# A three-layer graph convolution and a slice-attention block: rows projected before they are summed, and the layers' products split into high and low parts

## The chip, the cores and the metric

The kernel runs on one core of a Trainium2 chip, as one launch. The metric is the device time of that launch in microseconds (us). Smaller is better. The engines are TensorE (PE, with its weight loads as PEld), VectorE (DVE), ScalarE (ACT), GpSimd (POOL) and SyncE (SP), which here only issues DMAs.

## What is computed

```python
x = x + gnn(layernorm(x))             # x: (50000, 256) float32
x = x + ffn(layernorm(x)[None])[0]
# gnn, three times, W: 256 x 256, val from the degrees of the edges
h = x @ W
msg = val[:, None] * h[col]
x = relu(segment_sum(msg, row, num_segments=50000) + b)
# ffn: 8 heads of 64 channels, 64 slices
fx = x @ W_fx + b_fx ; xm = x @ W_x + b_x
w  = softmax((xm @ W_slice + b_slice) / temp)       # per row and head, 64 wide
tok = einsum(fx, w) / (sum over rows of w + 1e-5)   # a small attention follows
out = einsum(attention(tok), w) @ W_out + b_out
```

There are 25000 random edges, in pairs, and 50000 loops of a node on itself. `val` is `dinv[row] * cinv[col]`, so that a row of the sum is `dinv` of the row times the sum of the neighbours' rows, each already multiplied by its `cinv`.

## The kernel before

50000 rows are 391 tiles of 128 rows (NT). A tile of 256 features is 128 KB. The program is a row of stages with a barrier of all engines between them: weights and constants; a sweep over 588 columns of edges that gives each target row its slot (a slot is a place in the tile's list of neighbours' rows); the roots of the degrees; `layer_norm_pass`, which writes normalised rows times `cinv` to the first feature table; three times `layer`, twice plain and once "fused"; `slices`, the small attention; and `spread_back`, which mixes the slices back into the rows.

Inside a stage each engine has a loop of its own over the tiles, and `at(t, d, op)` in it means: in iteration t, do op for tile t + d. The order of the work on an engine is exactly the order of these lines; semaphores tie the engines together. `steps(...)` unrolls four iterations into one body of a hardware loop (8 or 16 where `buffers` says so).

A tile of a graph layer, before: SP loads its own rows (`load_own`), GpSimd gathers the rows of its neighbours into `others` with an indirect DMA (L1248; a fourth as often it first copies a group of row numbers, L1238). PE transposes the tile's own rows, scaled by `selfs`, into PSUM (L1278) and adds neighbours times a one-hot matrix `pick` (L1282). The result is the transposed sum. ACT copies it to SBUF (L1461), PE multiplies it with W (L1297, float32), DVE multiplies by `dinv` and adds the bias (L1356), ACT does the relu and multiplies by `cinv` (L1469), SP stores. The DVE also makes `pick` (L1348) and scales the own rows (L1163).

The fused layer does the sum in the same way, but its product with W is made of three products of float32r parts, `split_product` (L971 to L973: high times high, high times low, low times high; the low part is the difference, made by DVE in L1393). Then, for each tile: residual (L1369), statistics (L1374, L1378), GpSimd makes the inverse deviation with two tiny operations (L1222, L1224), DVE normalises (L1385), PE turns the tile (L1305), ACT and DVE copy its high and low part (L1477, L1400), PE makes the logits with `split_product` (512 wide), DVE adds their bias (L1407) and takes the maximum of each head (L1412), ACT does eight exponentials of 64 columns with their sums (L1486), DVE inverts the sums (L1417) and divides (L1426), which gives the slice weights `w`. PE adds `w` times the normalised rows to the tokens, which stay in PSUM (L1322: four products 256 wide), and GpSimd adds `w` to a running sum (L1231).

In the fused layer DVE's iteration t is: `with_bias(t+2)`, `add_bias(t)`, `maximum(t)`, `residual(t+2)`, `statistics(t+2)`, `turned_low(t+1)`, `mean_and_variance(t+2)`, `invert_sums(t-1)`, `pick_others(t+5)`, `sums_low(t+4)`, `divide(t-1)`, `normalise(t+2)`. ACT's is: `copy_turned(t+1)`, `copy_sums(t+4)`, `scale_own(t+5)`, `exponentials(t)`. GpSimd's is: `gather(t+6)`, `deviation(t+2)`, `add_weights(t-1)`.

## Time and profile before

| | us |
|---|---|
| median of 3 runs | 5668.38 (5663.7 to 5672.41) |
| the profiled execution, own time | 5662.2 |
| its span | 5660.4 |

| stage, from the timeline | us from the span's start |
|---|---|
| weights, edges, slots | 0 to 832 |
| inverse degrees | 832 to 1276 |
| `layer_norm_pass` | 1276 to 1586 |
| the two plain layers | 1596 to 2884 |
| the fused layer | 2893 to 4873 |
| `slices` | 4873 to 4932 |
| `spread_back` | 4932 to 5660 |

Over the span PE is busy 87%, DVE 80%, ACT 54%, GpSimd 56%. A profile's durations overlap: the next instruction of an engine begins before the one ahead of it is done, so what an operation costs its engine is the distance from its start to the next start, and that is read from a timeline. What the next stage waits for is the last engine of the stage before it; a share of busy time over the whole span mixes stages with different limits.

### The profile page before, as it was taken

What the parts mean: (1) busy time and instruction counts of PE and PEld (TensorE: products, weight loads), DVE (VectorE), ACT (ScalarE), POOL (GpSimd) and SP (SyncE); (2) the same over time, 40 slices, a digit from 0 to 9 for tenths busy, and PEclk for the clock granted to TensorE, in tenths of its full rate; (3) what the DMA queues carried; (4) which work ended last, traced back from release to release, by engine and by line L of the source; (5) the groups of instructions that cost most, each with busy time, mean ns of one, the idle gap of its engine ahead of it and who ended that gap; (6) DMA issues with size and microseconds to landing.
All of it is one profiled execution on the core that took longest, in us unless ns stands there. A gap on an engine that the chain in (4) does not pass through costs nothing. (4 is left out here: it accounts for less than half of the span.)

```text
span 5660.4 us, 153854 instructions
## 1 busy us (share of the span) xinstructions
PE 4941.6 (87%) x30148; PEld 3923.9 (69%) x30148; DVE 4554.1 (80%) x13641; ACT 3036.3 (54%) x10957; POOL 3182.6 (56%) x5235
## 2 busy tenths in 40 slices
PE   5999977760069998999989999999999999799999
PEld 2444432220058887888878888888888888599999
DVE  5999986659966665666679999999999999577777
ACT  3777753330034444444458887778777777333333
POOL 3666658874466665666657776667666766200000
PEclk9999989995589999999999999999999999799999
DMA  0000002219966665767744444444444444288888
GB/s 26 0 0 0 0 18 59 60 45 326 332 207 204 202 204 175 206 203 203 204 152 155 154 154 139 142 138 152 138 138 138 144 139 138 85 285 287 285 286 270
DMA packets 787874, 875.93 MB, mean 155 GB/s; under 512 B 102664, under 2 KB 655649, under 8 KB 787828
## 3 DMA queue, kind: packets, MB, share of 16 engines
q1 hardware_dynamic: 679908, 747.01, 41.6%
q0 software_dynamic: 56304, 77.18, 5.5%
q10 hardware_dynamic: 51616, 51.26, 2.6%
q8 instruction: 14, 0.23, 0.0%
q14 instruction: 32, 0.26, 0.0%
HBM read 592.86 MB, written 358.90 MB: 168 GB/s over the span
## 5 line engine op out<-in xcount | busy, mean ns | idle before, releaser
L1248 POOL DMA_INDIRECT others<-features,row x1173 | 1213.4, 1034 | 775.9 <-POOL row L1238 483.7
L1486 ACT ACTIVATE ex<-lg,nmx 128x64 f32<-128x64 f32 x3128 | 1039.2, 336 | 1.4 <-DVE nmx L1412 1.4
L1278 PE MATMUL ps_sum<-ident,scaled_own 128*128 128x128 f32 x2346 | 656.9, 280 | 378.7 <-DVE scaled_own L1163 361.6
L1282 PE MATMUL ps_sum<-pick,others 128*128 128x128 f32 x4692 | 857.0, 278 | 10.7 <-DMA others<-features,row 10.7
L1356 DVE SCALAR_TENSOR_TENSOR z<-ps_out,dinv,gb_sb 128x256 f32<-128x256 f32 x1173 | 564.6, 481 | 369.9 <-PE ps_out L1297 360.0
L1297 PE MATMUL ps_out<-gw_sb,sumT_all 128*128 128x256 f32 x3128 | 806.3, 380 | 0.0
L1282 PEld LDWEIGHTS ps_sum<-pick,others 128*128 128x128 f32 x4692 | 722.4, 194 | 35.6 <-DMA others<-features,row 11.6
L1469 ACT ACTIVATE y<-z,cinv 128x256 f32<-128x256 f32 x782 | 397.3, 508 | 649.3 <-DVE z L1356 643.1
L1322 PE MATMUL ps_tok<-xn,w 128*128 128x256 f32 x3128 | 739.3, 379 | 1.5 <-DVE w L1426 1.5
L1278 PEld LDWEIGHTS ps_sum<-ident,scaled_own 128*128 128x128 f32 x2346 | 333.0, 142 | 510.6 <-DVE scaled_own L1163 449.2
L1322 PEld LDWEIGHTS ps_tok<-xn,w 128*128 128x128 f32 x3128 | 591.4, 190 | 95.9 <-DVE w L1426 2.3
L1486 ACT ACTIVATION_READ_ACCUMULATOR ex<-lg,nmx 128x1 f32 x3128 | 594.0, 190 | 0.0
L1231 POOL TENSOR_TENSOR weight_sum<-weight_sum,w 128x512 f32<-128x512 f32 x391 | 526.1, 1345 | 89.8 <-DVE w L1426 89.8
L1297 PEld LDWEIGHTS ps_out<-gw_sb,sumT_all 128*128 128x128 f32 x3128 | 536.0, 191 | 41.0 <-ACT sumT_all L1461 0.5
L1732 ACT ACTIVATE o_wT_high<-o_psT 128x512 fp32r<-128x512 f32 x391 | 233.5, 597 | 505.1 <-PE o_psT L1709 505.1
L1461 ACT ACTIVATE sumT_all<-ps_sum 128x256 f32<-128x256 f32 x782 | 286.0, 366 | 358.6 <-PE ps_sum L1282 358.1
L971 PE MATMUL o_ps<-mix_high,o_wT_high 128*128 128x256 f32 x1564 | 470.7, 301 | 0.0
L447 ACT ACTIVATE other_hot<-tile_hot,other 128x391 f16<-128x391 f16 x588 | 365.8, 622 | 175.9 <-DVE tile_hot L538 175.9
L972 PE MATMUL o_ps<-mix_low,o_wT_high 128*128 128x256 f32 x1564 | 437.4, 280 | 0.0
L973 PE MATMUL o_ps<-mix_high,o_wT_low 128*128 128x256 f32 x1564 | 437.0, 279 | 0.0
L1744 DVE TENSOR_TENSOR o_wT_low<-o_psT,o_wT_high 128x512 fp32r<-128x512 f32 x391 | 270.4, 692 | 194.1 <-ACT o_wT_high L1732 194.1
L426 POOL TENSOR_SCALAR lane_hot<-iota,lane_col 128x128 f16<-128x128 f32 x588 | 353.7, 602 | 119.2 <-POOL lane_col L424 119.2
(266 smaller groups left out, 12709.5 us busy)
## 6 DMA issues: line engine op xcount, KB each, us to landing
own<-features SPq DMA_DIRECT2D x1173, 128.0 KB
features<-y SPq DMA_DIRECT2D x782, 128.0 KB
slice_weights<-w SPq DMA_DIRECT2D x391, 256.0 KB, 2.1
o_w<-slice_weights SPq DMA_DIRECT2D x195, 512.0 KB
x_rows<-y SPq DMA_DIRECT2D x391, 128.0 KB
xres<-in_x SPq DMA_DIRECT2D x390, 128.0 KB
o_x<-x_rows SPq DMA_DIRECT2D x195, 256.0 KB
out<-o_o SPq DMA_DIRECT2D x195, 256.0 KB
```

The costliest lines, as they stand in the source:

```text
L971: nc.tensor.matmul(out, high, right[0], start=start, stop=False)
L972: nc.tensor.matmul(out, high, right[1], start=False, stop=False)
L973: return nc.tensor.matmul(out, low, right[0], start=False, stop=stop)
L1231: nc.gpsimd.tensor_tensor(ws[0:n, :], ws[0:n, :], w[0:n, t.slot(B), :], ALU.add).then_inc(wsum_done, 1)
L1248: nc.gpsimd.indirect_dma_start(out=others[b][:], out_offset=None, in_=source[0:NT * P, :], in_offset=bass.IndirectOffsetOnAxis(ap=row[:, r ...
L1278: nc.tensor.matmul(ps_sum[b][:, part], scaled_own[:, q, part], ident[:], is_transpose=True, start=True, stop=False)
L1282: last = nc.tensor.matmul(ps_sum[b][:, part], others[o][:, part], pick[:, q, :], start=False, stop=True)
L1297: last = nc.tensor.matmul(ps_out[b], turned_sums[0], k["w"][:, f, :], start=first, stop=final)
L1322: last = nc.tensor.matmul(ps_tok[i // 2][:, i % 2, :], w[0:n, t.slot(B), i * P:(i + 1) * P], xn[0:n, t.slot(B), :], start=first and i % 2 ...
L1356: V.scalar_tensor_tensor(z[:, b, :], ps_out[b], dinv[:, bass.ds(t.n, 1)], k["b"], ALU.mult, ALU.add).then_inc(z_done, 1)
L1469: nc.scalar.activation(y[:, q, :], z[:, b, :], ACT.Relu, scale=k["cinv"][:, bass.ds(t.n, 1)]).then_inc(y_done, 1)
L1486: nc.scalar.activation(ex[:, b, part], lg[:, b, part], ACT.Exp, bias=nmx[:, b, h:h + 1], accum_out=tot[:, b, h:h + 1]).then_inc(exp_done, 1)
```

## The change

Each row is multiplied with W before the rows are summed, since the sum of rows times W is the sum of the products. So the first product moves into the pass that normalises the input (`project_first`), each plain layer sums the products, adds its bias, does the relu and multiplies with the *next* layer's W (`graph_layer`), and the last layer only sums (`last_layer`). In `graph_layer` that product is now made of high and low float32r parts (`split_product`); in `project_first` it is float32. `dinv` is multiplied into `pick` and into the scale of the own rows, for which one more array is kept (`slot_dinv`). In the last layer the sum isn't turned: one product 256 wide with `pick` as the weights, and the own rows are added by DVE from SBUF. Biases are put into PSUM by a product of their own (`bias_pick`). The exponentials and the maximum read the logits in PSUM, of which there are two buffers. `normalise` is ACT's, from a factor and a shift that DVE makes (`shift_of_mean`). The tokens are two products 512 wide in place of four 256 wide, and `slices` takes them so. Row numbers are copied four at a time in the last layer too.

Left out below: declarations, semaphores, and the small edits of the setup, of `slices` and of the degree stage (there `keep_values`, a copy of four values after each group of four tiles, and a few single operations).

```diff
-def layer_norm_pass(nc, x, to, NT, LAST, D, minus_half, eps, cinv, sb, sem):
+def project_first(nc, x, to, k, sb, ps, sem):
...
+            @block.tensor
+            def _(pe):
+                def turn(t, p):
+                    pe.wait_ge(xn_done, t.n + 1)
...
+                    for j in range(in_pair(t, p)):
+                        for f in range(FC):
+                            part = slice(f * P, (f + 1) * P)
+                            last = nc.tensor.transpose(ps_T[p][:, j, part], xn[:, t.slot(B), 2 * p + j, part],
+                                                       k["ident"][:])
+                    last.then_inc(turned, 1)
+
+                def project(t, p):
+                    pe.wait_ge(turned_copied, t.n * PAIRS + (p + 1))
...
+                    for j in range(in_pair(t, p)):
+                        for f in range(FC):
+                            last = nc.tensor.matmul(ps_out[p][:, j, :], xnT[:, p, j, f * P:(f + 1) * P],
+                                                    k["w"][:, f, :], start=(f == 0), stop=(f == FC - 1))
+                    last.then_inc(outs_done, 1)
+                for t in steps(pe, -1, NG, B, end=NG, ahead=1):
+                    for p in range(PAIRS):
+                        at(t, 1, lambda u: turn(u, p))
+                        at(t, 0, lambda u: project(u, p))
...
+                for t in steps(act, -1, NG + 1, B, end=NG, behind=1, ahead=1):
+                    for p in range(PAIRS):
+                        if p == 1:
+                            at(t, -1, store)
+                        at(t, 1, lambda u: copy_turned(u, p))
+                        at(t, 0, lambda u: scale_out(u, p))
...
+def graph_layer(nc, l, k, sb, ps, sem):
...
+                def aggregate(t):
...
+                    if t.reused(B):
+                        pe.wait_ge(relu_done, t.plus(1 - B).n)
+                    for f in range(FC):
+                        part = slice(f * P, (f + 1) * P)
+                        nc.tensor.matmul(ps_sum[q][:, part], scaled_own[:, q, part], ident[:], is_transpose=True,
+                                         start=True, stop=False)
+                        if f == 0:
+                            pe.wait_ge(others_in[o], t.uses(G) * 16 + 16)
+                        last = nc.tensor.matmul(ps_sum[q][:, part], others[o][:, part], pick[:, q, :],
+                                                start=False, stop=True)
+                    last.then_inc(sums, 1)
+
+                def project(t):
+                    b, q = t.slot(2), t.slot(B)
+                    pe.wait_ge(low_done, t.n + 1)
...
+                        last = split_product(nc, ps_out[b], [part[:, q, f * P:(f + 1) * P] for part in hT_parts],
+                                             [part[:, f, :] for part in k["w_parts"]], f == 0, f == FC - 1)
...
+                for t in steps(pe, -2, NT, G, end=NT, ahead=2, buffers=G):
+                    at(t, 2, aggregate)
+                    at(t, 0, project)
...
+                for t in steps(dve, -3, NT, B, end=NT, ahead=3):
+                    at(t, 3, pick_others)
+                    at(t, 1, low_part)
+                    at(t, 3, scale_own)
+                    at(t, 0, scale_out)
...
+def last_layer(nc, k, sb, ps, sem):
...
-                        for t in steps(pool, -6, NT + 1, B, end=NT, behind=1, ahead=6):
-                            at(t, 6, gather)
-                            at(t, 2, deviation)
-                            at(t, -1, add_weights)
...
+                    for t in steps(pool, -10, NT + 1, RING, end=NT, behind=1, ahead=10, buffers=RING):
+                        at(t, 3, deviation)
+                        at(t, 10, gather)
+                        at(t, -1, add_weights)
...
+                    nc.tensor.matmul(ps_sum[b], k["bias_pick"][:], k["gb_parts"][:], start=True, stop=False)
                     pe.wait_ge(picks, t.n + 1)
+                    pe.wait_ge(others_in[o], t.uses(G) * 16 + 16)
+                    nc.tensor.matmul(ps_sum[b], pick[:, q, :], others[o][:], start=False, stop=True).then_inc(sums, 1)
...
+                for t in steps(pe, -4, NT + 1, G, end=NT, behind=1, ahead=4, buffers=G):
+                    at(t, 1, turn)
+                    at(t, 4, aggregate)
+                    at(t, -1, tokens)
+                    at(t, 1, logits)
...
+                    V.scalar_tensor_tensor(pick[:, b, :], iota[:, :P], k["slot_node"][:, bass.ds(t.n, 1)],
+                                           k["slot_dinv"][:, bass.ds(t.n, 1)].to_broadcast([P, P]), ALU.is_equal,
+                                           ALU.mult).then_inc(picks, 1)
+
+                def add_own(t):
+                    b, q = t.slot(2), t.slot(B)
+                    dve.wait_ge(own_in[q], t.uses(B) * 16 + 16)
+                    dve.wait_ge(sums, t.n + 1)
+                    V.scalar_tensor_tensor(z[:, b, :], own[:, q, :], k["own_scale"][:, bass.ds(t.n, 1)], ps_sum[b],
+                                           ALU.mult, ALU.add).then_inc(z_done, 1)
...
+                def shift_of_mean(t):
+                    b = t.slot(2)
                     dve.wait_ge(rstd_done, t.n + 1)
...
+                    V.scalar_tensor_tensor(shift[:, b, :], mv[:, b, 0:1], -1.0, rstd[:, b, :], ALU.mult,
+                                           ALU.mult).then_inc(shift_done, 1)
...
+                    V.tensor_reduce(nmx[:, b, :], heads(ps_log[b]), AX.X, ALU.max, negate=True).then_inc(max_done, 1)
...
+                for t in steps(dve, -5, NT, B, end=NT, ahead=5):
+                    at(t, 0, maximum)
+                    at(t, 1, turned_low)
+                    at(t, 2, shift_of_mean)
+                    at(t, 3, add_own)
+                    at(t, 5, pick_others)
+                    at(t, 3, residual)
+                    at(t, 3, statistics)
+                    at(t, 3, mean_and_variance)
+                    at(t, 0, invert_sums)
+                    at(t, 0, divide)
...
+                def normalise(t):
+                    b, q = t.slot(2), t.slot(B)
+                    act.wait_ge(shift_done, t.n + 1)
+                    if t.reused(B):
+                        act.wait_ge(tokens_done, t.plus(1 - B).n)
+                    nc.scalar.activation(xn[:, q, :], y[:, q, :], ACT.Identity, bias=shift[:, b, :],
+                                         scale=rstd[:, b, :]).then_inc(xn_done, 1)
...
+                        nc.scalar.activation(ex[:, b, part], ps_log[b][:, part], ACT.Exp, bias=nmx[:, b, h:h + 1],
                                              accum_out=tot[:, b, h:h + 1]).then_inc(exp_done, 1)
...
+                for t in steps(act, -2, NT, B, end=NT, ahead=2):
+                    at(t, 1, copy_turned)
+                    at(t, 2, normalise)
+                    at(t, 0, exponentials)
```

## Rows read from the trace of the kernel before

**Rows 1.** Windows: core 0: us, PE, PEld, DVE, ACT, POOL busy, PEclk, DMA share, GB/s.

```profile
1276.00:1586.00 310.00, 0.00 (x0) 0.00 (x0) 290.41 (x1173) 0.00 (x0) 149.31 (x294) 0.50 1.01 328
...
1900.00:2100.00 200.00, 197.12 (x1242) 167.10 (x1241) 132.81 (x372) 96.62 (x248) 131.42 (x155) 1.00 0.69 203
```

**Rows 2.** Instructions of line L1426 (`divide`): ns min/median/max, first and last start.

```profile
L1426 DVE TENSOR_TENSOR w<-ex,rtot x391: 679/682/715, 2916.6 to 4872.1; 128x512 f32<-128x512 f32 x196
```

**Rows 3.** Timeline, fused layer, PE: start, us, engine, line, operation, records.

```profile
4005.80 1.89 PE L1322 MATMUL ps_tok<-xn,w 128*128 128x256 f32 x8
...
4007.53 0.38 PE L1305 MATMUL ps_T<-ident,xn 128*128 128x128 f32 x2
...
4007.75 0.27 PE L1278 MATMUL ps_sum<-ident,scaled_own 128*128 128x128 f32 x1
...
4008.33 0.36 PE L971 MATMUL ps_out<-gw_last_high,sumT_high 128*128 128x256 f32 x1
...
4009.12 0.39 PE L971 MATMUL ps_log<-wlog_high,xnT_high 128*128 128x512 f32 x1
```

**Rows 4.** Timeline, second plain layer, GpSimd.

```profile
2509.32 1.00 POOL L1248 DMA_INDIRECT others<-features,row  x1 [0.60 <-issue]
...
2511.47 1.02 POOL L1248 DMA_INDIRECT others<-features,row  x1 [0.87 <-POOL row L1238]
2512.80 0.99 POOL L1248 DMA_INDIRECT others<-features,row  x1 [0.30 <-issue]
2514.10 1.00 POOL L1248 DMA_INDIRECT others<-features,row  x1 [0.30 <-issue]
```

**Rows 5.** Timeline, last tile of the fused layer, where nothing else is in the way.

```profile
4869.04 0.35 ACT L1486 ACTIVATE ex<-lg,nmx 128x64 f32<-128x64 f32 x1 [0.99 <-DVE nmx L1412]
...
4871.83 0.20 DVE L1417 RECIPROCAL rtot<-tot 128x8 f32<-128x8 f32 x1 [1.99 <-ACT ex L1486]
4872.06 0.69 DVE L1426 TENSOR_TENSOR w<-ex,rtot 128x512 f32<-128x512 f32 x1
```

**Rows 6.** Timeline, fused layer near its end, DVE and GpSimd.

```profile
4850.05 0.68 DVE L1426 TENSOR_TENSOR w<-ex,rtot 128x512 f32<-128x512 f32 x1
...
4850.65 0.41 DVE L1385 TENSOR_SCALAR xn<-y,mv,rstd 128x256 f32<-128x256 f32 x1
...
4852.10 0.69 DVE L1412 TENSOR_REDUCE nmx<-lg 128x8 f32<-128x512 f32 x1
...
4852.71 0.42 DVE L1369 SCALAR_TENSOR_TENSOR y<-z,xres 128x256 f32<-128x256 f32 x1
...
4853.74 0.42 DVE L1400 TENSOR_TENSOR xnT_low<-ps_T,xnT_high 128x256 fp32r<-128x256 f32 x1 [0.15 <-ACT xnT_high L1477]
...
4854.08 0.17 DVE L1378 BATCH_NORM_AGGREGATE mv<-stats 128x2 f32<-128x6 f32 x1
...
4854.33 0.19 POOL L1222 TENSOR_TENSOR ve<-mv,eps 128x1 f32<-128x1 f32 x1 [2.14 <-DVE mv L1378]
```

**Rows 7.** Groups by line and shape, ACT: busy us, mean ns, idle before.

```profile
L1732 ACT ACTIVATE o_wT_high<-o_psT 128x512 fp32r<-128x512 f32 x391 | 233.5, 597 | 505.1 <-PE o_psT L1709 505.1
...
L1490 ACT ACTIVATE scaled_own<-own,selfs 128x256 f32<-128x256 f32 x391 | 195.6, 500 | 9.7 <-DMA own<-features 9.7
...
L1461 ACT ACTIVATE sumT_high<-ps_sum 128x256 fp32r<-128x256 f32 x391 | 150.4, 385 | 134.3 <-PE ps_sum L1282 134.0 <-issue 0.3
...
L1631 ACT ACTIVATE s_score<-s_score 64x512 f32<-64x512 f32 x1 | 0.6, 629 | 42.7 <-DVE s_score L1613 42.7
```

**Rows 8.** Timeline, fused layer, ACT: a scaling of 256 columns, then the exponentials.

```profile
4003.13 0.50 ACT L1490 ACTIVATE scaled_own<-own,selfs 128x256 f32<-128x256 f32 x1
...
4003.53 0.34 ACT L1486 ACTIVATE ex<-lg,nmx 128x64 f32<-128x64 f32 x1
```

**Rows 9.** Timeline, fused layer: GpSimd's running sum and DVE's `normalise`.

```profile
4000.02 1.26 POOL L1231 TENSOR_TENSOR weight_sum<-weight_sum,w 128x512 f32<-128x512 f32 x1
...
4000.08 1.37 DVE L1385 TENSOR_SCALAR xn<-y,mv,rstd 128x256 f32<-128x256 f32 x1 [0.47 <-POOL rstd L1224]
```

More of the change, by code:

```diff
@@ L274, in gnn_ffn @@
                 ]
-                LOADS = 16 * (len(pairs) + 1)
+                LOADS = 16 * (len(pairs) + 1 + LAYERS)
                 @block.sync
@@ L280, in _ @@
                         sp.dma_start(to, frm).then_inc(loaded, 16)
-                    with nc.allow_non_contiguous_dma("one small vector, once"):
+                    with nc.allow_non_contiguous_dma("small vectors, once"):
+                        for l in range(LAYERS):
+                            sp.dma_start(gbT[:, l, :], gb[l].rearrange("(f p) -> p f", p=P)).then_inc(loaded, 16)
                         sp.dma_start(bx_sb[:], b_x.rearrange("(h c) -> c h", c=C)).then_inc(loaded, 16)
@@ L877, in layer_norm_pass @@
         eps_t = sb("ln_eps", [P, T], c=c)
+        ps_T = [ps(f"ln_psT{i}", [P, 2, D], c) for i in range(PAIRS)]
+        ps_out = [ps(f"ln_ps_out{i}", [P, 2, D], c) for i in range(PAIRS)]
         cleared = sem("ln_cleared", c)
@@ L905, in _ @@
                             sp.dma_start(xin[0:n, b, j, :], x[r0:r0 + n, :]).then_inc(x_in[b], 16)
+                for t in steps(sp, 0, NG, B):
+                    load(t)
             @block.gpsimd
@@ L952, in _, with copy_turned @@
             @block.scalar
             def _(act):
-                for t in steps(act, 0, NG, B):
-                    b = t.slot(B)
-                    act.wait_ge(y_done, t.n + 1)
+                def copy_turned(t, p):
+                    act.wait_ge(turned, t.n * PAIRS + (p + 1))
+                    if t.reused(1):
+                        act.wait_ge(outs_done, t.plus(-1).n * PAIRS + (p + 1))
+                    m = in_pair(t, p)
+                    nc.scalar.activation(xnT[:, p, 0:m, :], ps_T[p][:, 0:m, :], ACT.Copy).then_inc(turned_copied, 1)
@@ new lines, in scale_out @@
+                def scale_out(t, p):
+                    b = t.slot(B)
+                    act.wait_ge(outs_done, t.n * PAIRS + (p + 1))
+                    if t.reused(B):
+                        act.wait_ge(y_out[b], t.uses(B) * 16)
+                    for j in range(in_pair(t, p)):
+                        n = t.n * T + (2 * p + j)
+                        last = nc.scalar.activation(y[:, b, 2 * p + j, :], ps_out[p][:, j, :], ACT.Copy,
+                                                    scale=cinv[:, bass.ds(n, 1)])
+                    last.then_inc(y_done, 1)
@@ L1095, in layer @@
         pick = sb("pick", [P, B, P], c=c)
-        sumT = [sb(f"sumT_{part}", [P, 2, D], FP32R if fused else FP32, c)
-                for part in (("high", "low") if fused else ("all",))]
-        z = sb("z", [P, 2, D], c=c)
+        hT = sb("hT", [P, B, D], c=c)
+        hT_parts = [sb(f"hT_{part}", [P, B, D], FP32R, c) for part in ("high", "low")]
         y = sb("y", [P, B, D], c=c)
-        ps_sum = [ps(f"ps_sum{l}_{i}", [P, D], c=c) for i in range(2)]
+        ps_sum = [ps(f"ps_sum{l}_{i}", [P, D], c=c) for i in range(B)]
         ps_out = [ps(f"ps_out{l}_{i}", [P, D], c=c) for i in range(2)]
@@ L1300, in turn @@
-                def turn(t):
-                    pe.wait_ge(xn_done, t.n + 1)
-                    if t.reused(1):
-                        pe.wait_ge(turned_rest, t.n)
-                    for f in range(FC):
-                        last = nc.tensor.transpose(ps_T[:, f * P:(f + 1) * P], xn[:, t.slot(B), f * P:(f + 1) * P], ident[:])
+                        last = nc.tensor.transpose(ps_T[b][:, part], xn[:, t.slot(B), part], ident[:])
                     last.then_inc(turned, 1)
                 def logits(t):
+                    b = t.slot(2)
@@ L1454, in _ @@
+                for f in range(FC):
+                    last = V.tensor_copy(token_sum[:, f, :], ps_tok[f])
+                last.then_inc(saved, 1)
+                dve.wait_ge(saved, 1)
             @block.scalar
             def _(act):
-                def copy_sums(t):
-                    b = t.slot(2)
-                    act.wait_ge(sums, t.n + 1)
-                    if t.reused(2):
-                        act.wait_ge(outs_done, t.plus(-1).n)
-                    nc.scalar.activation(sumT[0][:, b, :], ps_sum[b], ACT.Copy).then_inc(sums_copied, 1)
```

594 lines of the change are left out of this document (317 added, 277 removed).

## The prediction, made before the changed kernel ran

> **What bounds the kernel now.** I read the tenths of busy time in slices first, only to cut the span into its stages, and then each stage by itself, since each has another limit. In the normalising pass PE and ACT do nothing at all: in 310 us DVE is busy 290.41, the DMA engines are full (share 1.01, 328 GB/s), and PE's granted clock is 0.50, its lower level of 1.2 GHz, because it is idle [rows 1]. That is 310 / 391 = 0.79 us a tile. In the plain layers PE is the busiest engine: 197.12 of 200 us, with 1242 records at ten a tile, so 124.2 tiles and 1.61 us a tile, at full clock [rows 1]. In the fused layer the divisions, one a tile, start 2916.6 to 4872.1, 391 of them: 1955.5 / 390 = 5.014 us a tile [rows 2]. There DVE is the limit: its twelve operations have no gaps to speak of, and one of them is stretched from outside. `normalise` takes 0.41 us alone [rows 6] and 1.37 us when GpSimd's running sum began just before it [rows 9].
>
> So I look at four places: the normalising pass, the plain layers, the fused layer, and the small stages.
>
> **The normalising pass gets PE work.** For each tile two transposes of 128 columns and two float32 products of 256 columns. Eight records of 256 columns, which are four float32 products, take PE from 4005.80 to 4007.53, so 1.73 us and 0.43 for one; two transposes take from 4007.53 to 4007.75, so 0.22 [rows 3]. A tile costs PE 0.22 + 2 x 0.4325 = 1.085 us, and 391 tiles 424 us. That is more than the 0.79 us of DVE and DMA, so these are now hidden and PE is the bound. Of ACT's new copies and scalings I expect nothing on the path: per pair one copy of 512 columns out of PSUM (0.60) and two of 256 (up to 0.50 each), at most 1.6 us, with an issue of the store, against PE's 2.17 us a pair (all three durations: [rows 7]). With 3 us for a longer way through the first group: 424 + 3 - 310 = +117 us. The ends: +110 (no fill, a little overlap) and +130 (PE also waits between pairs). PE would have its full clock, as in every stage of the trace in which it works without pause [rows 1].
>
> **The plain layers lose float32 work and meet GpSimd.** Summing and split product together are exactly what the fused layer does now: from 4007.75 (first transpose of the sum) to 4009.12 (first record behind the product) are 1.37 us [rows 3], against 1.61 now. But PE isn't alone. A gather costs GpSimd 1.30 us from start to start (2512.80 to 2514.10), and every fourth, with its copy of row numbers, 2.15 us (2509.32 to 2511.47) [rows 4]. Four tiles take at least 3 x 1.30 + 2.15 = 6.05 us, 1.51 a tile. Nothing of this is changed. So the tile falls from 1.61 not to 1.37 but to 1.51 at best; I take 1.53, as two loops so close jostle each other. DVE has four operations of some 0.2 to 0.4 us from start to start and stays below, and so does ACT. 782 tiles x (1.53 - 1.61) = -63 us. The ends: -80 (1.51), and 0, where PE still waits for something at the old pace (own rows that come late, or DVE's order of four operations).
>
> **The fused layer: much work goes, but a ring is closed.** DVE loses the bias of the logits, the low part of the sum and `normalise`, and the stretch by GpSimd with it; it gains a tiny shift. PE loses the product with W and a part of the sum. Each engine alone would then be well under 5 us. What decides is the new order. In DVE's iteration t the maximum of tile t comes first and the division of tile *the same* t last (before, it was tile t-1's). ACT's iteration is `copy_turned(t+1)`, `normalise(t+2)`, `exponentials(t)`, and its `normalise(t+2)` waits for DVE's `shift_of_mean(t+2)`, third in DVE's iteration t. So every tile walks round one ring, and nothing of the next tile's ring can begin before it is closed:
>
> - maximum to `turned_low`: 0.61 (4852.10 to 4852.71 [rows 6])
> - `turned_low` to the shift: 0.34 (4853.74 to 4854.08 [rows 6])
> - the shift, and over to ACT: a tiny operation's start to the start on the other engine, 0.25 (4854.08 to 4854.33 [rows 6])
> - `normalise` to the first exponential: 0.40 with one pointer operand [rows 8]; it has two now. One pointer, with the source in SBUF instead of PSUM, made 500 out of 385 ns [rows 7]; most of that again for the second: 0.48 to 0.51, I take 0.48
> - eight exponentials to the reciprocal: 2.79 (4869.04 to 4871.83 [rows 5]). They now read PSUM. The nearest rows for that are 597 ns from PSUM and 629 ns from SBUF, both 512 columns without a pointer [rows 7]: 0.03 less for each, 0.25 in all, if it counts from start to start. So 2.54 to 2.79, I take the middle, 2.67
> - reciprocal to division: 0.23 (4871.83 to 4872.06 [rows 5])
> - division to the next maximum: 0.60 (4850.05 to 4850.65 [rows 6])
>
> The sum is 0.61 + 0.34 + 0.25 + 0.48 + 2.67 + 0.23 + 0.60 = 5.18 us, between 5.05 and 5.33. With a little for the loop's own branch, which now lies on the ring of two engines, I take 5.19: 391 x (5.19 - 5.014) = +69 us, with +14 and +125 as ends. All the other work of DVE (own rows, pick, residual, statistics: under 2 us) is hidden while ACT does its 3.2 us, and PE, with some 4.3 us by the rates of [rows 3], too. If that cover were gone it would cost the difference between its 4.3 and the ring, which is nothing. On SP's queue the loads go out seven tiles ahead, so the store of `w` in front of them delays nobody.
>
> **Small stages.** In the setup some nine more DVE operations of up to 0.7 us (a division of 512 columns takes 0.69 [rows 5]) lie on the path, and in the degree stage three at its end; the copies of four values fall where DVE waits anyway. `slices` loses eight transposes, two copies and a scaling and gets a longer sum. I put them against each other at 0, within 10 us either way.
>
> **The sum.** 5662.2 (the profiled execution's own time; the median of the runs is 6 us higher, and I leave that out) + 117 - 63 + 69 + 0 = 5785 us, 2.1% more than the median before. A measurement of this kernel can tell about 0.2% from no change.
>
> **The rivals.**
>
> *GpSimd holds the shift (slower still).* In the new order GpSimd's running sum is no longer started by the division just before but comes after `deviation(t+3)` and the gather. By the ring's times the statistics of t+3 are done 2.9 us into DVE's iteration, deviation and gather take until about 5.3, and the running sum, 1.26 us [rows 9], lies then at 0.2 to 1.5 of the next iteration; the shift is due at 0.95. If such an operation can hold the shift as it held `normalise` [rows 9], the ring grows by 0.55 us in three tiles of four (with a copy of row numbers it comes later): 391 x 0.41 = +160, so 5945 us. For it: the 0.96 us that `normalise` lost. Against it: that was a tensor-scalar operation of 256 columns, and the shift is of another kind, with two inputs of one column; no row shows that kind beside the running sum. The Trainium skill, SBUF — State Buffer, section Who interferes with whom, says that a Vector instruction with two SBUF inputs contends with a GpSimd instruction that reads SBUF, whichever starts second being blocked until the other is done; it has nothing to say on how short the input is. The shift has two SBUF inputs, so by that rule the rival holds; the trace of before has no such pair at that place, so I give it 0.30.
>
> *The ring doesn't bind (faster).* If the exponentials could start without `normalise` and the shift ahead of them, or the next maximum before the division, PE's 4.3 us would decide: 391 x (4.3 - 5.014) = -279, and 5662 + 117 - 63 - 279 = 5437 us. It beats the kernel before from the point where the fused tile falls under 4.88 us, that is by 0.31 less than my ring. For it: all four engines' own work is under 4.5 us. Against it: both orders are written out in the code. I give it 0.07, partly for a ring that is that much shorter than its rows.
>
> *The plain layers gain nothing.* Own rows or DVE's order keep 1.61: 5848 us. 0.08.
>
> *ACT's tables.* `normalise` uses Identity beside Exp. Copy beside Exp makes no table load in the trace, Identity isn't in it; if it needed another table, two loads a tile would come, of a length that the setup's loads have, over 1 us each: above 6500 us. The Trainium skill, ScalarE: Activation LUTs, section Table sets, has identity in every set, which speaks against it. 0.01.
>
> *It doesn't do what it says:* that the three-pass product shortens the plain layers is already half denied above, since GpSimd takes most of it; it is in the forecast.
>
> **How the numbers follow.** The forecast has 0.54 (5700 to 5850), the held shift 0.30 (5850 to 6000), the plain layers without gain 0.08, faster 0.07, tables 0.01. The range 5690 to 5960 leaves out the fast case, the tables and the upper tail of the held shift. Faster by over 0.2%: 0.08; within 0.2%: 0.03; slower: 0.89.
>
> **What would show it.** Right: in the first pass PE busy throughout and 1.08 us a tile; in the plain layers 1.5 us and GpSimd with gaps of no more than 0.3 us; in the last layer DVE idle over 1 us a tile before the reciprocal, with ACT's exponentials as the releaser, and ACT idle before `normalise`, with the shift as the releaser. The held shift would show as a tiny operation of up to 1 us beside the running sum. Wrong: DVE or ACT without gaps in the last layer, or PE at the lower clock in the first pass.

## The result: slower by 11.4%, far past the forecast

The changed kernel takes 6310.18 us (median of 4 runs, 6309.02 to 6312.31) against 5666.46 us (5663.70 to 5672.41): 1.1135 times the time of the kernel before, 95% interval 1.1116 to 1.1154. The forecast was 5785 us, with a range of 5690 to 5960. The sign was right, the size was not. The profiled execution has a span of 6307.3 us, against 5660.4.

Where the time went is read from four marks. A tile's `y` is the last operation of a tile in the plain layers (ACT's before, DVE's now), `w` is the division. First the row of the kernel before, then four of the kernel after; the columns are ns min/median/max, first and last start in us.

```profile
L1469 ACT ACTIVATE y<-z,cinv x782: 507/508/513, 1605.0 to 2882.7; 128x256 f32<-128x256 f32 x196
```

```profile
L1015 PEld LDWEIGHTS ln_psT<-ident,ln_xn x782: 139/141/230, 1285.2 to 1709.0; 128*128 128x128 f32 x196
...
L1025 PE MATMUL ln_ps_out<-gw_sb,ln_xnT x1564: 379/379/634, 1289.2 to 1713.3; 128*128 128x256 f32 x196
...
L1336 DVE TENSOR_SCALAR y<-ps_out,cinv x782: 465/484/486, 1737.9 to 3011.6; 128x256 f32<-128x256 f32 x196
...
L1638 DVE TENSOR_TENSOR w<-ex,rtot x391: 691/693/2580, 3046.5 to 5511.4; 128x512 f32<-128x512 f32 x196
```

| stretch | before, us | after, us | difference | forecast |
|---|---|---|---|---|
| start to the first `y` | 1605.0 | 1737.9 | +132.9 | +117 |
| first to last `y` (plain layers) | 1277.7 | 1273.7 | -4.0 | -63 |
| last `y` to the last division (last layer) | 1989.4 | 2499.8 | +510.4 | +69 |
| the rest | 788.3 | 795.9 | +7.6 | 0 |

The divisions of the last layer now start (5511.4 - 3046.5) / 390 = 6.32 us apart, against 5.014 [rows 2]. The maximum of their duration, 2580 ns beside a median of 693, is the first hint: the same instruction took at most 715 ns before [rows 2].

The windows of the kernel after, one for each stage, answer to [rows 1]; same columns.

```profile
1300.00:1600.00 300.00, 300.00 (x1664) 264.66 (x1663) 217.41 (x850) 184.40 (x417) 87.67 (x142) 1.00 0.79 246
2000.00:2300.00 300.00, 280.26 (x2240) 260.01 (x2239) 253.15 (x745) 194.57 (x561) 213.97 (x234) 1.00 0.70 204
...
4000.00:4400.00 400.00, 307.59 (x1008) 185.09 (x1007) 298.24 (x633) 207.96 (x1142) 197.74 (x267) 0.91 0.35 113
```

In the first pass PE is busy all the time at six records a tile: 300 x 6 / 1664 = 1.082 us a tile, 1.085 in the forecast. In a plain layer it has twelve records a tile, so 2240 / 12 = 186.7 tiles in 300 us, 1.607 us a tile: as before. In the last layer nobody is full, neither PE (0.77) nor DVE (0.75), ACT has 0.52, and the DMA share is 0.35. Where no engine is full, I look for an order that binds.

The timeline of the last layer, DVE and GpSimd with ACT's first and last link, over two tiles of the kernel after:

```profile
4496.12 0.20 DVE L1629 RECIPROCAL rtot<-tot 128x8 f32<-128x8 f32 x1 [1.13 <-ACT ex L1681]
4496.15 1.06 POOL L1504 DMA_INDIRECT others<-features,row  x1 [0.25 <-issue]
4496.52 2.55 DVE L1638 TENSOR_TENSOR w<-ex,rtot 128x512 f32<-128x512 f32 x1 [0.20 <-DVE rtot L1629]
4497.24 1.27 POOL L1495 TENSOR_TENSOR weight_sum<-weight_sum,w 128x512 f32<-128x512 f32 x1
4498.99 0.68 DVE L1624 TENSOR_REDUCE nmx<-ps_log 128x8 f32<-128x512 f32 x1
4499.60 0.41 DVE L1619 TENSOR_TENSOR xnT_low<-ps_T,xnT_high 128x256 fp32r<-128x256 f32 x1
4499.93 0.14 DVE L1611 SCALAR_TENSOR_TENSOR shift<-mv,rstd 128x1 f32<-128x1 f32 x1
...
4500.10 0.60 ACT L1671 ACTIVATE xn<-y,shift,rstd 128x256 f32<-128x256 f32 x1 [3.71 <-DVE shift L1611]
...
4500.61 0.29 ACT L1681 ACTIVATE ex<-ps_log,nmx 128x64 f32<-128x64 f32 x1
...
4503.10 0.20 DVE L1629 RECIPROCAL rtot<-tot 128x8 f32<-128x8 f32 x1 [1.13 <-ACT ex L1681]
4503.34 0.69 DVE L1638 TENSOR_TENSOR w<-ex,rtot 128x512 f32<-128x512 f32 x1
...
4505.04 1.28 POOL L1495 TENSOR_TENSOR weight_sum<-weight_sum,w 128x512 f32<-128x512 f32 x1
4505.31 1.04 DVE L1611 SCALAR_TENSOR_TENSOR shift<-mv,rstd 128x1 f32<-128x1 f32 x1
```

The ring of the forecast is all there, and where nothing disturbs it, its terms are right within 0.2 us: 0.61 from the maximum to the low part, 0.33 on to the shift, 0.17 over to ACT, 0.51 to the first exponential, 2.49 to the reciprocal, 0.24 to the division. What the forecast did not have is the division of 2.55 us, which ends only when GpSimd's running sum is over, and in the next tile the shift of one column that takes 1.04 us beside the next running sum. On the mean of the window from 3500 to 4900 us the division takes 1478 ns (691 at the least) and the shift 581 (142 at the least). The running sum hits one of the two in nearly every tile: from 3500 to 4700 us, 83 of 190 divisions and 103 of 189 shifts are held.

### The profile page after: what moved, and what is told of

It reads as the page before. It is cut to its first block and busy times, and to the rows that moved or that the text cites. A ratio compares the mean times of both kernels' runs of the same rounds, so it can differ in the third digit from the quotient of the medians.

```text
span 6307.3 us, 151770 instructions
## 1 busy us (share of the span) xinstructions
PE 5331.5 (85%) x29350; PEld 3836.9 (61%) x29350; DVE 4795.5 (76%) x13746; ACT 3293.2 (52%) x11935; POOL 3071.2 (49%) x4846
## 5 line engine op out<-in xcount | busy, mean ns | idle before, releaser
L1555 PE MATMUL ps_tok<-w,xn 128*128 128x512 f32 x1564 | 899.0, 704 | 586.0 <-DVE w L1638 586.0
L1681 ACT ACTIVATE ex<-ps_log,nmx 128x64 f32<-128x64 f32 x3128 | 926.6, 318 | 2.9 <-DVE nmx L1624 2.9
L1555 PEld LDWEIGHTS ps_tok<-w,xn 128*128 128x128 f32 x1564 | 294.7, 206 | 943.8 <-DVE w L1638 723.2
L1361 ACT ACTIVATE hT<-ps_sum,gbT 128x128 f32<-128x128 f32 x1564 | 490.0, 365 | 455.2 <-PE ps_sum L1292 324.7
L1681 ACT ACTIVATION_READ_ACCUMULATOR ex<-ps_log,nmx 128x1 f32 x3128 | 665.3, 213 | 0.0
L1638 DVE TENSOR_TENSOR w<-ex,rtot 128x512 f32<-128x512 f32 x391 | 573.1, 1466 | 46.1 <-DVE rtot L1629 39.2
L1336 DVE TENSOR_SCALAR y<-ps_out,cinv 128x256 f32<-128x256 f32 x782 | 378.3, 484 | 192.0 <-PE ps_out L1078 180.6
L1076 PE MATMUL ps_out<-gw_high,hT_high 128*128 128x256 f32 x1564 | 505.1, 323 | 0.4 <-DVE hT_low L1343 0.4
L1078 PE MATMUL ps_out<-gw_high,hT_low 128*128 128x256 f32 x1564 | 440.8, 282 | 0.0
L1077 PE MATMUL ps_out<-gw_low,hT_high 128*128 128x256 f32 x1564 | 440.2, 281 | 0.0
```

The costliest lines, as they stand in the source:

```text
L1076: nc.tensor.matmul(out, high, right[0], start=start, stop=False)
L1077: nc.tensor.matmul(out, high, right[1], start=False, stop=False)
L1078: return nc.tensor.matmul(out, low, right[0], start=False, stop=stop)
L1361: last = nc.scalar.activation(hT[:, q, part], ps_sum[q][:, part], ACT.Relu, bias=k["bT"][:, f:f + 1])
L1555: last = nc.tensor.matmul(ps_tok[f], xn[0:n, q, f * P:(f + 1) * P], w[0:n, q, :], start=first, stop=final, skip_group_check=True)
L1638: V.tensor_tensor(heads(w[:, q, :]), heads(ex[:, b, :]), rtot[:, b, :].unsqueeze(2).to_broadcast([P, H, C]), ALU.mult).then_inc(w_done, 1)
```

## The experiments

The theory after this reading: GpSimd's running sum holds DVE operations whose inputs lie in SBUF, and since all of DVE's order lies on the ring, each hold lengthens it. The rivals: the gather holds DVE; or the ring is longer by itself, or PE, whose granted clock is 0.91 in that window, sets the pace. "us a tile" below is the distance of the divisions. The kernel before ran between 5547 and 5695 us in the comparisons of these runs, and what makes it vary isn't shown, so the intervals of some ratios are a per cent wide to either side. The changed kernels repeat within 0.3%, and the stages that an edit leaves alone agree from run to run (the first `y` starts at 1737.1 to 1740.0 us in all but `half_product`). So I compare them with each other.

**The running sum taken away.**

```diff
-nc.gpsimd.tensor_tensor(ws[0:n, :], ws[0:n, :], w[0:n, t.slot(B), :], ALU.add)
+nc.gpsimd.tensor_tensor(ws[0:n, 0:1], ws[0:n, 0:1], w[0:n, t.slot(B), 0:1], ALU.add)
```

> The changed kernel with GpSimd's running sum of the slice weights cut to one column of 512 (the other 511 are left out, so the output is not the reference's). The last layer takes 6.32 us a tile in the changed kernel. Theory: 0.78 us of it is the division and 0.44 us the shift, both held by this one GpSimd operation; without it the ring of the two engines remains, 0.61 + 0.33 + 0.17 + 0.51 + 2.49 + 0.24 + 0.60 = 4.95 us, read where neither is held, and the total falls by 391 x 1.37 = 535 to about 5775 us. Rival (the gather holds the division, since it runs at the same time): the division stays long, only the shift is freed, 5.9 us a tile, 6140 us. Rival (the exponentials' ring alone, no holding): no change, 6310 us.

5824.68 us, ratio 1.0264 (1.0159 to 1.0369), 5.06 us a tile. The division of this kernel, columns as above:

```profile
L1638 DVE TENSOR_TENSOR w<-ex,rtot x391: 691/693/758, 3049.2 to 5023.4; 128x512 f32<-128x512 f32 x196
```

No division is held any more, though the gathers are all there: the gather is not what holds it. One instruction cut short gives back 6.32 - 5.06 = 1.26 us a tile. What is left, 5.06, is within the forecast's bounds for the ring, 5.05 to 5.33. PE isn't what paced the 6.32 either: from 3500 to 4900 us of the changed kernel, the maximum waited for PE only 8.9 us in 221 tiles.

**The sum kept, the inputs of the held operations moved.** First the exponentials stay in PSUM and the division reads them there; then the shift gets a form with one tensor input as well (`rstd` as a per-partition scalar).

```diff
-V.tensor_tensor(heads(w[:, q, :]), heads(ex[:, b, :]), ...)
+V.tensor_tensor(heads(w[:, q, :]), heads(ps_log[b]), ...)
...
-V.scalar_tensor_tensor(shift[:, b, :], mv[:, b, 0:1], -1.0, rstd[:, b, :], ALU.mult, ALU.mult)
+V.tensor_scalar(shift[:, b, :], mv[:, b, 0:1], rstd[:, b, :], -1.0, ALU.mult, ALU.mult)
```

> The changed kernel, all of its work kept, but the exponentials are written back over the logits in PSUM, so that the division has one input in SBUF (the small inverses) and one in PSUM, not two in SBUF. Theory (an operation of VectorE with two tensor inputs in SBUF is held while GpSimd reads SBUF): the division is 0.69 us for every tile, the shift is still held (two inputs in SBUF), so about 4.95 + 0.45 to 0.6 = 5.4 to 5.55 us a tile and 5950 to 6010 us in all. Rival (any operation of VectorE that touches SBUF is held, whatever its inputs): the division stays at 1.47 us on average, 6310 us.

> As the run before it (exponentials kept in PSUM), and the shift is a tensor-scalar operation: the mean is its only tensor input, the inverse deviation a pointer operand. Nothing of the work is left out. Theory: neither is held any more although the running sum is whole, 4.95 us a tile, about 5775 us, as without the running sum. Rival (a tensor-scalar is held too, as the normalising was in the kernel before): the shift is held as before, 5950 to 6010 us.

`ex_psum`: 6057.14 us, ratio 1.0674 (1.0564 to 1.0783), (5255.8 - 3047.0) / 390 = 5.66 us a tile. `one_input`: 5862.61 us, 1.0331 (1.0225 to 1.0437), (5062.9 - 3048.4) / 390 = 5.17. The group of the shift from 3500 to 4900 us, busy us and mean ns, first in `ex_psum`, then in `one_input`:

```profile
L1610 DVE SCALAR_TENSOR_TENSOR shift<-mv,rstd 128x1 f32<-128x1 f32 x246 | 189.7, 771 | 0.0
```

```profile
L1610 DVE TENSOR_SCALAR shift<-mv,rstd 128x1 f32<-128x1 f32 x270 | 55.0, 204 | 0.0
```

With the sum at its full length the division is free once its input is in PSUM, and the shift once it has one tensor input. In `ex_psum` the shift is held, 0.57 us longer than in `one_input`, and the tile is 0.50 us longer. In `one_input` it is `pick` that is held, 1349 instead of 340 ns, mostly in DVE's slack. Both runs are slower than expected, by 0.11 and 0.22 us a tile; half or more of that is the ring, which I had taken as 4.95 and which is 5.06.

**The sum one tile sooner.** GpSimd's order in the loop was `deviation`, `gather`, `add_weights`; now `add_weights` is first and so has to wait for the division just made.

```diff
+at(t, -1, add_weights)
 at(t, 3, deviation)
 at(t, 10, gather)
-at(t, -1, add_weights)
```

> The changed kernel with only the order on GpSimd changed: the running sum of tile t-1 comes first in its iteration, ahead of the deviation and the gather, not last. Theory: it then starts right behind the division of t-1, lasts 1.28 us into the next iteration and holds the shift, due at 0.94, by about 0.4 us every time, but is over long before the division: 5.35 to 5.5 us a tile, 5930 to 5990 us. Rival (the gather holds the division): it then still does, about 5.9 us a tile or more, above 6100 us.

6074.71 us, 1.0705 (1.0595 to 1.0814), (5273.5 - 3049.1) / 390 = 5.70. No division is above 694 ns, and the shift, with 800 ns, is held more than ever: the hold has moved to the next operation with two inputs. It is 0.66 us (800 - 142), not the 0.4 expected, and 5.06 + 0.66 = 5.72 is the tile.

**The order of the ring.** If 5.06 is the ring, then taking the maximum and the low part out of it should give 0.95 us. DVE makes the shift of tile t+2 first:

```diff
+at(t, 2, shift_of_mean)
 at(t, 0, maximum)
 at(t, 1, turned_low)
-at(t, 2, shift_of_mean)
```

> The changed kernel with the shift of tile t+2 ahead of the maximum of tile t and of the low part in DVE's order of the last layer; nothing else is changed. Theory (every tile walks round one ring, in which the maximum and the low part, 0.6 + 0.3 us, stand before the shift, and the holds by GpSimd's running sum lie on it too): the maximum then runs beside ACT's normalise, 0.95 us leave the ring, the holds of the division stay: 5.3 to 5.6 us a tile in the last layer instead of 6.32, 5910 to 6030 us in all. Rival (PE's 4.1 us of work with its waits, or ACT, set the pace and the ring only follows): less than 0.2 us a tile, above 6230 us.

> The changed kernel with three edits in the last layer: exponentials kept in PSUM, the shift with one tensor input (both as in one_input, 5.17 us a tile), and the shift ahead of the maximum in DVE's order (as in shift_first). Theory (what is left without holds is the ring of my forecast, and it is a matter of DVE's order): the ring becomes reciprocal, division, shift, normalise, exponentials, 0.24 + 0.69 + 0.2 to 0.5 + 0.7 + 2.45 = 4.3 to 4.6 us, close to PE's 4.1 us of work: 4.25 to 4.6 us a tile, 5500 to 5640 us in all, below the kernel before. Rival (without holds another resource, ACT or PE with its waits, needs 5 us): 4.9 us or more, above 5750 us.

`shift_first`: 6019.66 us, ratio 1.0656 (1.0554 to 1.0758), (5217.7 - 3048.3) / 390 = 5.56 us a tile. The number is as expected, but by luck: the division, which was to stay held, is free with 704 ns on the mean, `pick` is held with 1504, and DVE waits 0.46 us a tile for GpSimd's `rstd` before the shift. `ring_unheld`, the same with the two edits of `one_input`, was expected near 4.4 and missed by far: 5860.72 us, 1.0490 (1.0424 to 1.0556), (5057.4 - 3047.8) / 390 = 5.15, no better than `one_input`. Its window, and then its group of `pick`:

```profile
4000.00:4400.00 400.00, 339.40 (x1234) 206.05 (x1235) 361.26 (x773) 264.85 (x1387) 243.00 (x329) 1.00 0.42 139
```

```profile
L1572 DVE SCALAR_TENSOR_TENSOR pick<-iota,slot_node,slot_dinv 128x128 f32<-128x128 f32 x271 | 407.7, 1505 | 0.0
```

DVE is now busy for 361 of 400 us, and the rest is mostly its wait for results of its own (21.2 us ahead of `mv`, 8.2 ahead of the division). The hold has gone to `pick`, 1505 ns instead of 340, and with it DVE's ten operations fill 5.15 us. So this run did not show whether the ring had opened. That was told apart by taking both away, the sum (one column) and the order:

> The changed kernel with GpSimd's running sum cut to one column (most of it is left out; that alone gave 5.06 us a tile) and with the shift ahead of the maximum in DVE's order. Theory (5.06 us without holds is the ring of my forecast): maximum and low part, 0.95 us, leave it, and PE's work, 4.1 to 4.4 us, decides: 4.2 to 4.5 us a tile, 5825 - 390 x 0.55 to 0.85 = 5490 to 5610 us. Rival (5.06 is not the ring but another limit, since the same reordering gained nothing in ring_unheld, 5.15 us): 4.95 us or more, above 5780 us.

5503.45 us, ratio 0.9894 (0.9859 to 0.9930). (4706.0 - 3048.9) / 390 = 4.25 us a tile, and PE is busy for 299.29 of the 300 us from 3700 on. Against `tiny_sum` the order alone gives 0.81 us a tile. The 5.06 us were the ring, and under it lies PE, near the 4.3 us that the forecast gave it.

**Where the sum does no harm.** `shift`, `maximum`, `turned_low` and `add_own` were not held in `ring_unheld`: the first has one input of one column, the others read PSUM. From the shift's start to that of `pick` there are 1.44 us, more than the sum's 1.26. GpSimd's order `deviation`, sum, `gather` puts it there. It was tried on the changed kernel by itself, and on `ring_and_graph` (the edits of `ring_unheld` and the one in DVE's order of the plain layers, below).

```diff
 at(t, 3, deviation)
-at(t, 10, gather)
 at(t, -1, add_weights)
+at(t, 10, gather)
```

> The changed kernel with one edit: GpSimd's order in the last layer made deviation, running sum, gather (before: deviation, gather, running sum). Theory (what a hold costs goes by what DVE is doing when the running sum starts): the sum now starts when the deviation is done, about 0.7 us before the division, which is held for the rest of it, 0.5 us instead of 0.8 on the mean and up to 1.9; the shift is free: 5.3 to 5.8 us a tile, 5900 to 6110 us. Rival (the gather holds DVE too, and just changes places with the sum): 6.2 us or more, above 6260 us.

> ring_unheld and graph_order together. The two stages are apart, so the gains add: 28 us less than ring_unheld, 5470 to 5610 us, and faster than the kernel before by 1 to 3.5%. Rival (the holds come back elsewhere, on pick or on the residual, and eat the gain): within 0.5% of the kernel before or slower.

> ring_and_graph, and GpSimd's order made deviation, running sum, gather. Theory (in ring_and_graph DVE is full, with pick held 1.51 instead of 0.34 us; the running sum would now lie beside division, shift, maximum, low part and z, which were not held in that kernel, and pick would be free): DVE falls to 4.0 us, and the ring and PE decide: 4.35 to 4.5 us a tile instead of 5.16, 5826 - 390 x 0.65 to 0.8 = 5515 to 5575 us, below the kernel before. Rival (the gather then holds pick, or the sum holds the shift or the next operation): 4.9 us or more, above 5720 us.

`sum_between`: 6035.70 us, 1.0851 (1.0812 to 1.0889), (5234.7 - 3047.7) / 390 = 5.61; the division is held for the rest of the sum, 1251 ns on the mean, and the shift is free with 143. `ring_and_graph`: 5826.39 us, 1.0427 (1.0378 to 1.0476): the stages do add, 34 us where 28 were expected, but the expected total of 5470 to 5610 missed as that of `ring_unheld` had, and it stands above the kernel before. `ring_and_between`: 5488.36 us, 0.9867 (0.9840 to 0.9894), (4687.4 - 3015.5) / 390 = 4.29 us a tile. Its window, and then `pick`:

```profile
3700.00:4000.00 300.00, 299.56 (x1120) 186.21 (x1119) 247.35 (x700) 240.51 (x1258) 216.49 (x297) 1.00 0.51 168
```

```profile
L1572 DVE SCALAR_TENSOR_TENSOR pick<-iota,slot_node,slot_dinv 128x128 f32<-128x128 f32 x272 | 93.9, 345 | 0.0
```

One swap of two lines on GpSimd, 338 us less, of which the last layer gives 0.87 us a tile (5.16 to 4.29). PE is full and `pick` free. The gather lies beside `pick` now and does not hold it.

**Is one tensor input enough?** `pick` as tensor-scalar, with two per-partition scalars, in `ring_and_graph`.

> ring_and_graph, and pick in both kinds of layers made as tensor-scalar with two pointer scalars, so with one tensor input. Theory (a hold needs two tensor inputs in SBUF): pick falls to its free 0.25 us in the last layer, where DVE had slack, so 0 to 0.2 us a tile there; in the plain layers GpSimd's gathers are less disturbed, 0 to 0.04 us a tile: 0 to 100 us less than ring_and_graph. Rival (a DVE operation that writes SBUF is held whatever its inputs): pick stays at 0.8 us or more in the last layer.

5810.26 us, ratio 1.0398 (1.0350 to 1.0447), and `pick` is still held:

```profile
L1572 DVE TENSOR_SCALAR pick<-iota,slot_node,slot_dinv 128x128 f32<-128x128 f32 x274 | 395.1, 1442 | 0.0
```

In the plain layers, where there is no running sum, the same operation takes 354 ns (1900 to 2900 us). The rival stood, against my rule of the two inputs: one tensor of 128 columns from SBUF to SBUF is held as well, as `normalise` was in [rows 9], while one column is not (204 ns). The Trainium skill, SBUF — State Buffer, section Who interferes with whom, has both: two SBUF inputs contend with a GpSimd instruction that reads SBUF, and tensor-scalar can go into a two-port mode that contends too. These runs agree with the first by the shift's 771 ns. The 1442 ns fit the second, but no run shows which mode `pick` ran in.

**The plain layers.** By the waits of the kernel after, from 2000 to 2300 us, PE's weight loads wait for `scaled_own` and DVE's `y` for PE (columns: engine, line, released by: us in total, times, longest):

```profile
POOL others L1268 <- PE ps_sum L1292: 66.4, 128, 2.2
DVE y L1336 <- PE ps_out L1078: 42.2, 93, 0.6
...
PEld ps_sum L1288 <- DVE scaled_own L1328: 28.9, 70, 0.6
```

DVE and PE wait for each other: a ring of two tiles from `scale_own` over sum, product and `scale_out`, then through `pick_others` and `low_part` to the next `scale_own`. The timeline of the kernel after shows one round of it:

```profile
2000.62 0.48 DVE L1336 TENSOR_SCALAR y<-ps_out,cinv 128x256 f32<-128x256 f32 x1 [0.42 <-PE ps_out L1078]
...
2001.14 0.35 DVE L1318 SCALAR_TENSOR_TENSOR pick<-iota,slot_node,slot_dinv 128x128 f32<-128x128 f32 x1
...
2001.41 0.42 DVE L1343 TENSOR_TENSOR hT_low<-hT,hT_high 128x256 fp32r<-128x256 f32 x1
...
2001.74 0.35 DVE L1328 TENSOR_SCALAR scaled_own<-own,own_scale 128x256 f32<-128x256 f32 x1
...
2002.15 0.33 PE L1288 MATMUL ps_sum<-ident,scaled_own 128*128 128x128 f32 x1 [0.28 <-DVE scaled_own L1328]
...
2003.89 0.48 DVE L1336 TENSOR_SCALAR y<-ps_out,cinv 128x256 f32<-128x256 f32 x1 [0.54 <-PE ps_out L1078]
```

From the first `y` shown to the last are two tiles, 3.27 us. Two edits: `low_part` behind `scale_own`, and on top of that GpSimd's row numbers copied for eight tiles at a time.

```diff
 at(t, 3, pick_others)
-at(t, 1, low_part)
 at(t, 3, scale_own)
+at(t, 1, low_part)
 at(t, 0, scale_out)
...
-AHEAD, ROWS, RING = 8, 4, 16
+AHEAD, ROWS, RING = 8, 8, 16
```

> The changed kernel with DVE's order in the plain layers made pick, scale own rows, low part, scale out (before: pick, low part, scale own, scale out); nothing else is changed. Theory (a ring of two tiles: product -> scale_out -> pick, low part, scale_own -> sum -> product, 3.2 us): the low part, 0.3 us, leaves the ring, which becomes 2.9 us for two tiles, and GpSimd's gathers (1.51 us a tile) decide: 1.61 falls to 1.51 to 1.55 us a tile, 782 x 0.06 to 0.10 = 50 to 80 us, about 6245 us. Rival (PE itself needs 1.6 us a tile, or the rows come late): no change, 6310. The last layer stays at 6.32 us a tile by both.

> graph_order with GpSimd's copy of row numbers made for eight tiles instead of four (in the last layer too). Theory (with DVE's order mended the plain layers go at GpSimd's pace, 1.57 us a tile, of which the copy with its way to the next gather is 0.85 / 4 = 0.21): half of that goes, 1.46 to 1.50 us a tile, 782 x 0.07 to 0.11 = 55 to 85 us less than graph_order's 6282. Rival (PE or the arrival of gathered rows sets 1.57): within 15 us of graph_order. In the last layer no change by either.

> ring_and_between, and the copy of row numbers made for eight tiles instead of four. The gain of graph_rows8 over graph_order (91 us) should stand beside the others: 5425 to 5490 us, 1 to 4% under the kernel before. Rival (last layer, where GpSimd is busier, loses): less than 60 us gained.

`graph_order`: 6282.25 us, ratio 1.1123 (1.1017 to 1.1229). The plain layers, first to last `y`, take 1242.0 us, 31.7 less: right in sign, but less than the 50 to 80 expected, for at 1.57 us a tile (300 x 12 / 2296 records, from 2000 us on) GpSimd's pace is there; its waits for PE are down from 66.4 to 18.5 us. `graph_rows8`: 6190.89 us, 1.1082 (1.1012 to 1.1151); 1180.5 us from first to last `y`, 61.5 less, and 1.49 us a tile in the same window. So the copy was on the path. Another 32 us go from the last `y` to the last division (2498.9 to 2467.0), which I had not expected; why is not shown. `between_rows8`, all together, 5433.70 us, 0.9771 (0.9741 to 0.9802): it beats both kernels.

**The first pass.** Only the first of the two products of a tile is made.

> The changed kernel, but the first product takes only the first 128 of the 256 columns of each row (half of the product is left out). Theory (PE is the bound of the first pass, 0.22 + 2 x 0.4325 = 1.085 us a tile, and ACT's copies and the DMAs are hidden): 0.43 us of PE go, the next bound is DVE's and the DMA engines' 0.79 us of the old pass, so 0.79 to 0.87 us a tile, 391 x 0.22 to 0.29 = 85 to 115 us less, about 6210 us. Rival (the pass waits for ACT's copies or for DMA and PE is only just as long): less than 30 us, above 6280 us.

6197.55 us, ratio 1.0976 (1.0871 to 1.1081), 113 us less than the changed kernel (85 to 115 expected). Its window:

```profile
1300.00:1600.00 300.00, 266.30 (x1508) 209.20 (x1505) 273.36 (x1104) 249.60 (x570) 122.65 (x184) 1.00 1.00 327
```

At four records a tile, 300 x 4 / 1508 = 0.80 us a tile, and the DMA engines are full as in the old pass (327 GB/s; 328 in [rows 1]). PE is the bound of the new pass by 0.29 us a tile, and ACT's copies are hidden.

**The kernel before with its sum cut to one column.**

> The kernel before, with GpSimd's running sum of the last layer cut from 512 columns to one (most of that sum is left out). Theory (a DVE operation with its inputs in SBUF is held while the running sum runs; here it was normalise, 1.37 instead of 0.41 us, on a DVE that is the bound): up to 0.96 us a tile goes, until PE, whose work there is longer than in the changed kernel, becomes the bound: 4.3 to 4.8 us a tile instead of 5.01, 5390 to 5590 us in all. Rival (the stretch of normalise was slack, other waits take its place): 5640 to 5680 us.

5531.54 us, 0.9790 (0.9697 to 0.9884). (4743.8 - 2917.2) / 390 = 4.68 us a tile; `normalise` takes 408 ns and PE is busy 400 of 400 us. The old kernel paid for the same hold, 0.33 us a tile.

## Why the forecast was wrong

- *The first pass, +117.* Right. PE's transposes and products run from 1285.2 to 1713.3, 428 us where 424 + 3 were forecast; the pass starts some 4 us later than it did, and the first tile of the next stage takes a little longer, which makes +133 at the first `y`. `half_product` shows the bound and the cover.
- *The plain layers, -63.* Wrong: -4. The step that failed is "DVE has four operations of some 0.2 to 0.4 us from start to start and stays below". DVE's busy time does stay below, but its order closes a ring of two tiles with PE, of 3.2 us. The rival that named DVE's order (5848 us, chance 0.08) was the true one; `graph_order` shows it, with 32 of the 59 us. GpSimd's bound of 1.51 was the next one, and a little low: 1.57.
- *The last layer, +69.* The ring was right in place and size: 5.18 forecast, 5.06 with no hold (`tiny_sum`), and opening it gives 0.81 (`tiny_shift_first`). The step that failed is the sum of the ring: its terms were all free durations. The forecast put the holds by GpSimd's running sum at nothing: that of the shift stood only in a rival, that of the division (0.60 to the next maximum) nowhere. The held terms are 1.478 - 0.691 = 0.79 us for the division and 0.581 - 0.142 = 0.44 for the shift: 5.06 + 0.79 + 0.44 = 6.29 of the 6.32 measured. Over 391 tiles they are 481 us. With the 59 us of the plain layers, less the 51 by which the ring was shorter than the 5.19 of the sum, that is 489 of the miss of 525; the other two stretches hold 24 more (132.9 - 117 and 7.6), and 12 are not placed.
- *The rival of the held shift, 0.30.* It had the mechanism and, with 0.41 against 0.44 us a tile, the size for the shift. It was no alternative to the ring but came on top of it: DVE is idle for 1.13 us before the reciprocal, as the forecast has it, and the shift takes 1.04 us beside the sum, as the rival has it. But I asked only what the sum would find at the place where an undisturbed ring puts it. The sum met the shift in 103 of 189 tiles and the division in 83. That the longer ring itself moves the sum against DVE, and so onto the division, is my reading and no run tests it alone. By the rule of the Trainium skill quoted there, whatever has two SBUF inputs was at risk, the division with them; the runs agree with it down to one column (581 to 800 ns instead of 142).
- *The other rivals.* "The ring doesn't bind", 5437 us, is what `ring_and_between` reaches by opening it (5488). ACT's tables: `normalise` takes 600 ns, and the whole last layer has one table load, of 1283 ns.
- *Small stages, 0.* +7.6 behind the last division, and the few us ahead of the first pass: within 10.

## What to carry over

When a change closes a ring between engines, walk it with the durations that its operations have beside their neighbours, not with their free ones, and list for each shared resource every operation on the ring that it can hold. Where no engine of a stage is full, look for the order that binds it. There one line moved can be worth hundreds of us: 338 for a swap on an engine that was idle for 0.39 of the time, once the ring was open, and 274 for the same swap by itself. When a hold is taken from one operation, look which one gets it next.

## What the runs showed that I had not expected

- An operation of DVE can be held for longer than the running sum lasts: the division at 4496.52 is 2.55 us long, 1.86 more than free, beside a sum of 1.27. It began while a gather was under way; with the sum cut short the same place costs nothing (758 ns at most). A held operation ends at a fixed distance behind the sum, wherever it began: the division 0.56 us (4499.07 against 4498.51; in `sum_between` too), the shift 0.03, `pick` 0.16. So it does next to none of its work until the sum is over. The rule of the Trainium skill that the prediction gives blocks whichever starts second; by the profile this division started 0.72 us first. Why it was held all the same stays open.
- It works both ways. In `shift_first` the division starts within 0.2 us of GpSimd's `rstd`, a power of one column, and that takes 1011 ns on the mean against 566 in `graph_order`; the shift then waits for it. In `ring_unheld`, where the division reads PSUM, the two start as close together (4004.64 and 4004.67), and `rstd` takes 0.56 us.
- An exponential of 64 columns out of PSUM comes every 0.29 us, 2.49 for the eight with the way to the reciprocal, against 2.79 from SBUF [rows 5]. Of that gain of 0.30 the forecast took 0.12.
- PE's granted clock was 0.91 from 4000 to 4400 us of the changed kernel, a mean over its two levels, 1.2 and 2.4 GHz. PE was busy for 0.77 of that time, with waits for the division of up to 4.4 us. In `sum_between` it was 1.00, with PE busy for 0.78 and waits of up to 1.7 us. The product of 512 columns with `w` took 704 ns on the mean against 620 in `shift_first`.
